# Four-layer graph attention on eight cores: who does the first subtraction of a three-part bf16 split

### Which function is being tuned?

```python
for L in (0, 1, 2, 3):
    x = x + layer_L(relu(layernorm(x)), adj)

# the third layer (L2): additive graph attention, 8 heads of 32 values
h = (x @ W).reshape(b, n, H, D)
s_i = einsum('bnhd,hd->bnh', h, a1)
s_j = einsum('bnhd,hd->bnh', h, a2)
e = leaky_relu(s_i[:, :, None, :] + s_j[:, None, :, :], negative_slope=0.2)
alpha = softmax(where(adj != 0, e, -inf), axis=2)
out = elu(einsum('bijh,bjhd->bihd', alpha, h))
```

### What does the change do?

The subtraction of step `xa` is issued by GpSimd, with a wait on both halves of `xp`, and VectorE's is gone. The semaphore that ScalarE waits on before the middle part is now raised by GpSimd. GpSimd's walk through the table has no delays, so it does the four `xa` of a graph and then the four `xb`.

```diff
--- before.py
+++ after.py
@@ -136,7 +136,7 @@
     "v0": {"v_made": "pe", "v_ready": "act"}, "vp": {"v_made": "pe", "v_ready": "act"},
     "qk": {"qk_made": "pe", "hi_ready": "act", "lo_ready": "dve"},
     "rows": {"rows_made": "pe", "rows_ready": "dve"}, "cols": {"cols_made": "pe", "cols_ready": "act"},
-    "xp": {"xpa_ready": "dve", "xp_ready": "pool"}, "xa": {"xhi_ready": "act", "xrest_ready": "dve"},
+    "xp": {"xpa_ready": "dve", "xp_ready": "pool"}, "xa": {"xhi_ready": "act", "xrest_ready": "pool"},
     "xb": {"xmid_ready": "act", "xlo_ready": "pool"}, "ms": {"ms_made": "pe", "ms_ready": "act"},
     "bc": {"bc_made": "pe", "edges_ready": "dve"},
     "pc": {"pc_made": "pe", "pc_ready": "act", "head_ready": "pool"},
@@ -546,6 +546,12 @@
                     pool.wait_ge(S["elu_ready"], done("elu_ready", step))
                     gp.tensor_tensor(x[g][:, half, :], z[g][:, half, :], x[g][:, half, :], ALU.add)\
                         .then_inc(S["xsum_ready"], 1)
+                if kind == "xa":
+                    t = step[2]
+                    pool.wait_ge(S["xhi_ready"], done("xhi_ready", step))
+                    pool.wait_ge(S["xpa_ready"], done("xpa_ready", ("xp", v)))
+                    gp.tensor_tensor(vx[:, t, :, :], vx[:, t, :, :], part3[0][:, t, :, :], ALU.subtract)\
+                        .then_inc(S["xrest_ready"], 1)
                 if kind == "xb":
                     t = step[2]
                     pool.wait_ge(S["xmid_ready"], done("xmid_ready", step))
@@ -845,11 +851,6 @@
                         fac = fa[g][:, t, :].rearrange("p (h o) -> p h o", o=1).broadcast_to([P, H, DK])
                         ins = vec.tensor_tensor(vx[:, t, :, 0:DK], src, fac, ALU.mult)
                     ins.then_inc(S["xpa_ready"], 1)
-                if kind == "xa":
-                    t = step[2]
-                    dve.wait_ge(S["xhi_ready"], done("xhi_ready", step))
-                    vec.tensor_tensor(vx[:, t, :, :], vx[:, t, :, :], part3[0][:, t, :, :], ALU.subtract)\
-                        .then_inc(S["xrest_ready"], 1)
                 if kind == "bc":
 
                     h = step[2]
```

### What did one profiled run look like?

One profiled execution on the slowest core, in us unless ns is written; L12 is line 12 of the kernel. 1 busy time (PEld: TensorE's weight loads), 2 busy tenths in 40 slices (PEclk: granted clock), 3 DMA queues, 4 the chain that ended last, 5 costly groups with the idle time before them and its releaser, 6 DMA issues. The chain is left out here.

```text
span 341.1 us, 7451 instructions; the slowest of 8 cores (335.1 to 341.1 us)
## 1 busy us (share of the span) xinstructions
PE 300.4 (88%) x2652; PEld 227.1 (67%) x2652; DVE 256.2 (75%) x621; ACT 225.1 (66%) x527; POOL 76.5 (22%) x128
## 2 busy tenths in 40 slices
PE   0859988899999998899879889989985999999994
PEld 0737865566686676689665667579854676687773
DVE  3456885599888898988695498998959638968824
ACT  1125734499898688869786077855876749978821
POOL 2010131250000104537831011715854000000000
PEclk9996999999999999999979999999997699999999
DMA  6980000707160073000000440044000062800001
GB/s 125 296 288 1 2 0 20 167 20 167 40 147 1 3 152 97 0 5 2 4 0 2 92 94 0 3 89 100 4 0 0 2 134 55 185 2 31 34 2 61
DMA packets 14954, 20.68 MB, mean 61 GB/s; under 512 B 2371, under 2 KB 7750, under 8 KB 14918
## 3 DMA queue, kind: packets, MB, share of 16 engines
q1 hardware_dynamic: 14918, 20.20, 24.6%
HBM read 6.56 MB, written 1.05 MB: 22 GB/s over the span
## 5 line engine op out<-in xcount | busy, mean ns | idle before, releaser
L796 DVE CUSTOM_DVE_ANT_0 probs<-pscore,mask 128x512 f32<-128x512 f32 x128 | 84.6, 686 | 25.3 <-issue 22.6
L667 ACT ACTIVATE probs<-probs,shift 128x512 f32<-128x512 f32 x128 | 91.5, 718 | 7.9 <-DVE shift L796 7.6
L1038 PE MATMUL ptrans<-ident,probs 128*128 128x128 f32 x544 | 81.9, 282 | 12.2 <-ACT probs_t L676 7.6
L1038 PEld LDWEIGHTS ptrans<-ident,probs 128*128 128x128 f32 x544 | 64.2, 144 | 33.6 <-ACT probs L667 13.9
L1031 PE MATMUL pscore<-stack 96*128 96x512 f32 x128 | 57.9, 494 | 3.2 <-DMA stack<-split 2.9
L676 ACT ACTIVATE probs_t<-ptrans 128x512 f32<-128x512 f32 x82 | 47.6, 593 | 10.8 <-PE ptrans L1038 10.0
L401 DVE COPY probs_t<-ptrans 128x512 f32<-128x512 f32 x46 | 31.0, 685 | 1.7 <-PE ptrans L1038 1.6
L1064 PE MATMUL pout<-probs_t,val 128*32 128x256 f32 x512 | 30.9, 382 | 0.9 <-ACT val L601 0.9
L1031 PEld LDWEIGHTS pscore<-stack 96*128 96x128 f32 x128 | 23.3, 196 | 9.9 <-DMA stack<-split 5.3
L1134 PE MATMUL ptrans<-part,edges 128*128 128x66 bf16 x768 | 25.5, 193 | 0.0
L1134 PEld LDWEIGHTS ptrans<-part,edges 128*128 128x128 bf16 x768 | 24.4, 97 | 1.5 <-issue 1.0
(11 more groups left out here) (136 smaller groups left out, 493.9 us busy)
## 6 DMA issues: line engine op xcount, KB each, us to landing
stack<-split SPq DMA_DIRECT2D x96, 128.0 KB, 2.4
probs_t<-in_adj SPq DMA_DIRECT2D x2, 1024.0 KB, 9.5
x<-in_x SPq DMA_DIRECT2D x8, 128.0 KB, 5.0
result<-hn SPq DMA_DIRECT2D x4, 256.0 KB, 2.1
w_v<-in_wv SPq DMA_DIRECT2D x2, 256.0 KB, 7.5
w_qk<-in_wg SPq DMA_DIRECT2D x1, 512.0 KB, 4.2
ot<-in_w0t SPq DMA_DIRECT2D x1, 256.0 KB, 4.1
w_s<-in_w SPq DMA_DIRECT2D x1, 256.0 KB, 6.1
```

Of the source, the lines that this page charges most:

```text
L667: sc.activation(buf[:, :], buf[:, :], ACT.Exp, scale=-1.0, bias=shift[g][:, step[2]:step[2] + 1], accum_out=sums[g][:, b, t, head:head + 1 ...
L796: vec.tensor_tensor_reduce(out=probs[turn(step, SCORES) % RING][:, :], in0=pscore[turn(step, SCORE_BANKS) % 3][:, :], in1=mask[g][:, t, :] ...
L1038: last = nc.tensor.transpose(dst[:, P * c:P * c + P], src[:, P * c:P * c + P], ident[:, :])
```

### What were the times without the change?

| | |
|---|---|
| time, median of 3 runs (lowest, highest) | 343.35 us (342.12, 343.37) |
| span of the profiled execution, slowest core | 341.1 us |
| spans of the eight cores | 335.1 to 341.1 us |
| busy in the span: TensorE, VectorE, ScalarE, GpSimd | 88%, 75%, 66%, 22% |

### Faster or slower?

The kernel now needs 1.5% more time.

| | before | after |
|---|---|---|
| time, median of 5 (lowest, highest) | 343.35 us (342.12, 343.76) | 348.25 us (347.59, 377.14) |
| ratio to before, 95% interval | | 1.0146 (1.0123 to 1.0168): +5.0 us (4.2 to 5.8) |
| span of the profiled execution, slowest core | 341.1 us | 346.3 us |
| VectorE, GpSimd busy in it | 256.2, 76.5 us | 249.3, 84.2 us |

The change made the kernel 1.5% slower. VectorE lost 7 us of work and GpSimd gained 8 us. The five executions after took 347.59 to 348.43 us but for one, slow at 377.14 us with a lower clock on one die (0.83 to 0.87), which the ratio leaves out. Ratios and medians of few executions can differ by some tenths of a microsecond; where a difference to before is given as one number, it is the ratio's.

The account below looks back on a forecast made before the run. The prediction took GpSimd's last low part to bound the start of TensorE's neighbour sums: stalls of 3.0 and 2.1 us (5.1 us), less 2 us given back, make +3.1 us on 343.35 us, so 346.4 us, range 342.9 to 349.5 us.

Parts of the forecast that it names:

- the low parts already set the start of the sums, and TensorE can't make up a stall behind it: Third layer's neighbour sums: first-graph weight load at 141.45 us follows GpSimd's last subtraction at 141.23 us; TensorE then full.
- the sums start 3.0 and 2.1 us later: Neighbour sums, first and second graph: GpSimd's eight subtractions at 1.3 us each delay the last low part by that much.
- VectorE's relief gives 2 us back: Later, around 170 to 180 us: 8.1 us taken off VectorE returns 2 us of the 5.1 us of stalls.
- The strongest way to the other side: VectorE, 97 to 100% busy ahead of both products, paces the layers; relief outlasts stalls, about 341.5 us; chance of faster 0.08.

### Why was the prediction right in direction and range, and where its steps missed?

The forecast was 346.4 us, slower than 343.35 us, with a range of 342.9 to 349.5 us. The kernel took 348.25 us, 5.0 us more than before where 3.1 us were forecast.

**The cause.** For each graph the third layer's values are cut into three bf16 parts, and TensorE's neighbour sums start when the last low part is there. GpSimd made the low parts already; with the first subtraction it has eight operations of 1.19 us almost in a row instead of four. The sums start 1.94 us later in the first graph and 0.71 us later in the second, counted from GpSimd's first product for these values. Behind TensorE's wait (2.63 and 2.04 us) its clock falls on six of eight cores in each graph, from 2.4 GHz to 1.2 GHz, and the sums then last 1.58 us longer. With four more subtractions per graph on GpSimd and VectorE's kept, the loss was at least as large (349.31 us against 342.35 us before, ratio 1.018); there the two engines' subtractions also slowed each other. With the change made and useless matmuls in the gap, the kernel took 345.56 us where the change without them took 348.45 us, beside 342.3 us before. So of the 6.2 us lost in that comparison, 2.9 us are the clock and 3.3 us are left without it. The late starts, 2.5 us in all in the filled kernel, account for most of the 3.3 us; the other 0.8 us is not explained.

**The step: the low parts already set the start of the sums, and TensorE can't make up a stall behind it.** The second half is right. The stretch from the end of the sums to the third layer's output kept its length, 23.3 to 23.7 us in the first graph and 22.3 to 22.7 us in the second. The first half holds for the kernel after, where the sums start 0.14 us behind the last low part. Before, they started 0.33 and 0.48 us behind it, with no idle time of TensorE in front of them. The low parts could come 0.2 and 0.3 us later there and cost nothing.

**The step: the sums start 3.0 and 2.1 us later.** Both terms were too large; the sums started 1.94 and 0.71 us later, the last low part came 2.1 and 1.1 us later. The eight operations were put at 10.4 us and took 9.4 us in the first graph and 9.2 us in the second. One was put at 1.3 us, near the mean of 1.36 us in the trace before. But that mean held the hindrance by VectorE's own subtraction, which the change takes away: after it all sixteen took 1.185 to 1.201 us. The same instructions before, min/median/max in ns:

```profile
L851 DVE TENSOR_TENSOR vx<-vx,part x8: 692/894/1635, 134.2 to 221.1; 128x528 f32<-128x528 f32 x8
L552 POOL TENSOR_TENSOR part<-vx,part x8: 1183/1194/1662, 135.7 to 223.5; 128x528 bf16<-128x528 f32 x8
```

The rest of the error is the room between the last low part and the sums: in the second graph the forecast compared the last low part before (224.70 us) with the one after, where it should have taken TensorE's start (225.18 us). The Trainium skill, page "SBUF — State Buffer", section "SBUF: two separate sides", says that VectorE's operations with two SBUF inputs and GpSimd's that read SBUF take one port pair in turns, each for a whole instruction. The traces agree: VectorE's subtraction takes 0.69 us alone and up to 1.69 us beside GpSimd's, GpSimd's 1.19 us alone and up to 1.66 us.

**The step: VectorE's relief gives 2 us back.** Wrong; nothing came back. VectorE is 75% busy over the span, but 8.1 us less work on it shortened nothing behind the sums. With the first subtraction on no engine at all, the kernel took 340.18 us against 342.35 us (ratio 0.9922, 2.7 us), and the earlier starts of the sums, 1.2 and 1.7 us, are the whole gain. In the changed kernel even that is lost: TensorE reaches the sums about 0.7 and 1.3 us earlier and waits there. On the one core whose clock did not fall, the time from GpSimd's first product for these values to the end was 213.5 us, 2.8 us above the average before; its two late starts add up to 2.65 us. The idle 2.9 us of TensorE between 170 and 180 us, taken as room for the relief, gave nothing back.

**The missing term.** No fall of the clock was in the sum. Before, the stretch of the sums ran at a granted clock of 1.00. But the forecast expected TensorE to wait for 2 to 3 us in front of dense products, and the trace before showed what follows such a wait. Its window from 170 to 180 us, with the granted clock as the third number from the end, then the products behind the longest wait in it, and four of the same products ahead of that wait:

```profile
170.00:180.00 10.00, 7.11 (x49) 5.70 (x53) 8.81 (x24) 8.21 (x20) 3.17 (x4) 0.83 0.00 0
```

```profile
171.60 0.60 PE L1038 MATMUL ptrans<-ident,probs 128*128 128x128 f32 x4
174.32 1.08 PE L1038 MATMUL ptrans<-ident,probs 128*128 128x128 f32 x4 [2.12 <-ACT probs_t L676]
```

The forecast used this window for the idle time and passed over the 0.83. The Trainium skill, page "TensorE: Matmul & The Clock Gate", section "Part 1: The HAM clock gate", says that "the default state is throttled, and activity releases the throttle"; the granted clock of 0.79 and 0.81 in the two stretches behind the gaps agrees with that. The forecast's 5.1 us of stalls, before the 2 us given back, come close to the measured 5.0 us only because this missing term makes up for the stalls that were taken too large. That the total fell inside the range owes something to luck: the stalls and the relief were taken too large, and the clock at nothing.

**The strongest way to the other side** was that VectorE paces the layers, with 341.5 us. It did not happen: with the first subtraction on no engine the kernel gained 2.7 us, which is the most that the relief gives, and with it on GpSimd the starts of the sums moved the other way.

### What carries over to other kernels?

Before work goes to an idle engine, ask where that engine's present work ends in time: 22% busy over the span says little if its last operation is what TensorE waits for. Take the cost of one operation from a row where the other engine is out of the way, if the change puts it out of the way. Where a change makes TensorE wait in front of dense products, add the slower products behind the gap to the sum, and try what filling the gap gives back.

### What did the hardware show beyond what was expected?

- A gap of TensorE of 2.04 or 2.63 us was enough for the granted clock to fall behind it, but not each time: with the same gap it fell on six of eight cores in each graph in one execution, and on eight and on four in another. It cost 1.58 us on the 48 products of a graph where it fell fully. The cores differ, and the slowest core had both falls in both executions.
- Useless matmuls in that gap, 2.5 us of them in the first graph, kept the clock at 1.00 through the sums on all eight cores and took 2.9 us off the time.
- The wait right in front of the dense products is not all that counts. With four extra subtractions per graph on GpSimd, the clock fell on four cores before the second graph's sums began; TensorE had waited for 1.89 us some 5 us ahead of them, and on one of the four it went into the sums without any gap.
- GpSimd's subtraction of 528 elements in 128 partitions takes 1.19 us with VectorE out of the way and VectorE's 0.69 us. Side by side both rise, to 1.65 us for GpSimd's and 1.50 us for VectorE's in the median, with four extra ones per graph on GpSimd.
